# Projection stage of a transformer layer: order of VectorE's and the DMA queue's work between products

**Trace summary.** The page is one execution under the profiler, slowest core; times in us unless marked ns, Lnnn a source line. Parts: engine busy times, 40 slices in busy tenths (PEclk is TensorE's granted clock), DMA queues, the critical chain, the costliest instruction groups (busy, mean ns, idle before and its releaser), DMA issues. The chain is left out here.

```text
span 2716.2 us, 63954 instructions
## 1 busy us (share of the span) xinstructions
PE 2621.3 (97%) x27040; PEld 1163.4 (43%) x27040; DVE 1854.9 (68%) x3073; ACT 1633.2 (60%) x2593; POOL 1754.9 (65%) x903
## 2 busy tenths in 40 slices
PE   5989789999999999999999999999799999999999
PEld 4444333444444444344444344443244444444444
DVE  6878688888888888888888888888532342334231
ACT  2334318888888888888888888888632133213312
POOL 1666538999999999999999999999722120211110
PEclk9999889999999999999999999999899999999999
DMA  6556420111111111111111111110012111201110
GB/s 230 185 177 194 130 84 28 44 30 40 34 29 42 38 32 34 40 32 38 35 35 39 30 36 44 30 51 12 11 55 62 47 32 47 63 16 57 53 32 16
DMA packets 150650, 153.66 MB, mean 57 GB/s; under 512 B 53550, under 2 KB 115374, under 8 KB 149334
## 3 DMA queue, kind: packets, MB, share of 16 engines
q1 hardware_dynamic: 149496, 148.71, 17.8%
q10 hardware_dynamic: 868, 0.86, 0.1%
HBM read 99.16 MB, written 42.76 MB: 52 GB/s over the span
## 5 line engine op out<-in xcount | busy, mean ns | idle before, releaser
L1300 ACT ACTIVATE probs<-st_ps,sc 128x512 f32<-128x512 f32 x2048 | 1268.7, 687 | 259.2 <-PE st_ps L1486 252.6
L1327 DVE TENSOR_REDUCE block_max<-max_ps 128x1 f32<-128x512 f32 x1984 | 1253.6, 684 | 213.7 <-PE max_ps L1416 206.1
L1221 POOL TENSOR_TENSOR psum<-probs 128x1024 f32<-128x1024 f32 x448 | 1056.9, 2389 | 137.8 <-PE l_ps L1514 137.8
L1718 PE MATMUL y_ps<-w,gh 128*128 128x512 f16 x1536 | 332.8, 379 | 0.0
L1799 ACT ACTIVATE gf<-u_ps,b,sc 128x512 f32<-128x512 f32 x128 | 99.5, 778 | 360.3 <-PE u_ps L1708 329.7
L1233 POOL TENSOR_TENSOR psum<-psum,probs 128x1024 f32<-128x1024 f32 x128 | 301.0, 2392 | 0.0
L1776 DVE SCALAR_TENSOR_TENSOR gh<-gf,sc,gh 128x512 f16<-128x512 f32 x128 | 105.6, 830 | 261.1 <-ACT gh L1818 261.1
L1501 PE MATMUL o_ps<-probs,vst 128*32 128x512 f32 x2064 | 269.2, 594 | 0.0
L1501 PE MATMUL o_ps<-probs,values_or_outputs 128*32 128x512 f32 x2048 | 267.6, 592 | 0.0
L1514 PE MATMUL l_ps<-psum,ones 128*32 128x512 f32 x1808 | 236.0, 592 | 2.5 <-POOL psum L1221 2.3
L1718 PEld LDWEIGHTS y_ps<-w,gh 128*128 128x128 f16 x1536 | 150.3, 98 | 181.3
(11 more groups left out here) (157 smaller groups left out, 2785.8 us busy)
## 6 DMA issues: line engine op xcount, KB each, us to landing
keys_or_tokens<-in_L_cond_ff_w SPq DMA_DIRECT2D x16, 1024.0 KB, 7.5
inv_sum<-inverses SPq DMA_DIRECT2D x132, 64.0 KB, 2.0
v<-vt SPq DMA_DIRECT2D x8, 1024.0 KB, 5.8
keys_or_tokens<-in_x SPq DMA_DIRECT2D x8, 1024.0 KB, 8.1
out<-keys_or_tokens SPq DMA_DIRECT2D x7, 1024.0 KB, 4.2
o_hi<-ohl SPq DMA_DIRECT2D x33, 128.0 KB, 1.9
o_lo<-ohl SPq DMA_DIRECT2D x33, 128.0 KB, 1.9
adaw<-in_L_cond_ada_w SPq DMA_DIRECT2D x2, 2048.0 KB, 12.3
```

The source lines that it names most:

```text
L1221: pool.tensor_tensor(psum2[:, slot_of(u, j), heads, :], probs[:, k % NSLOT, heads, :], probs[:, (k + 1) % NSLOT, heads, :], ALU.add).then_ ...
L1300: act.activation(probs[:, kt % NSLOT, hd, :], st_ps[:, n % RING, :], ACT.Exp, scale=keep["sc"][:, C_ALPHA:C_ALPHA + 1]).then_inc(probs_rea ...
L1327: dve.reduce_max(block_max[:, par, j // NQ, j % NQ:j % NQ + 1], max_ps[:, slot, :], AX.X).then_inc(max_used, 1)
L1718: mm = pe.matmul(y_ps[:, t % 2, :], gh[:, gp, m, t * P:(t + 1) * P], keep["w2"][:, wp, m, :], start=n == 0 and m == 0, stop=n == 2 and m = ...
```

**Timings so far.**

| what | value |
|---|---|
| median of 3 runs | 2717.53 us |
| the profiled execution, its span | 2718.24 us, 2716.2 us |
| TensorE busy, of the span | 2621.3 us, 97% |
| VectorE, ScalarE, GpSimd busy | 68%, 60%, 65% |
| mean granted TensorE clock, of full speed | 0.986 |
| TensorE busy from 170 to 210 us (granted clock) | 33.54 us (0.87) |
| TensorE busy from 290 to 330 us (granted clock) | 28.77 us (0.83) |
| VectorE in chunk 2: bounds for the second norm begin, next table products begin | 150.01 us, 151.95 us |

**Task.**

```python
B, S, H, NH = 2, 2048, 512, 16          # two sequences of 2048 tokens, FF = 4 * H
h = ada_norm(x, cond, ln1_g, ln1_b, ada1_w, ada1_b)     # layer norm, then scale and shift
q, k, v = split_heads(h @ wq + bq), split_heads(h @ wk + bk), split_heads(h @ wv + bv)
q, k = apply_rotary(q, sin, cos), apply_rotary(k, sin, cos)
attn = softmax(q @ k.T / sqrt(HD))
x = x + merge(attn @ v) @ wo + bo
h = ada_norm(x, cond, ln2_g, ln2_b, ada2_w, ada2_b)
return x + gelu(h @ ff_w1 + ff_b1) @ ff_w2 + ff_b2
```

**Modification.** Four things are moved, none is taken away. The normalisation of a group is done in three pieces: the statistics after tile 3, the inverse deviations after tile 5, the subtraction and scaling after tile 7 (all three stood after tile 3). The two weight pieces of chunks 2 to 5 are split one at a time: the high parts on ScalarE after tiles 4 and 5, the low parts on VectorE after the values' tiles 1 and 2 (they stood at the end of the chunk, in chunk 5 both in the middle). In chunk 2, the bounds and scales that only the later stages need come after the last values' tile. The first attention unit's load is issued at the end of chunk 5, ahead of the store of its values, and the early blocks begin one tile sooner, with tile 4 of chunk 6. For chunks 0 to 5 VectorE takes the values' tiles 0 and 1 ahead of tiles 6 and 7, as before.

```diff
@@ -106,9 +106,19 @@
 
 def layer_norm_stats(dve, steps, src, stats, mv, var, tmp, rstd, passed):
 
+    token_stats(dve, steps, src, stats, passed)
+    inverse_deviations(dve, steps, stats, mv, var, tmp, rstd, passed)
+
+
+def token_stats(dve, steps, src, stats, passed):
+
     for t in range(TT):
         last = dve.bn_stats(stats[:, t, :], src[:, t, :])
     steps.then(last, passed)
+
+
+def inverse_deviations(dve, steps, stats, mv, var, tmp, rstd, passed):
+
     for t in range(TT):
         last = dve.bn_aggr(mv[:, t, :], stats[:, t, :])
     steps.then(last)
@@ -537,10 +547,12 @@
         FIRST, SPLIT_IN = 2, 4
         NT = 2 * FT
         PROD = 4
-        LAST_SPLIT = FIRST + SPLIT_IN - 1
+        SCALE_STEPS = 10
+        SPLIT_LOW_AFTER, SPLIT_HIGH_AFTER = (1, 2), (4, 5)
         HALVES = (range(FT // 2), range(FT // 2, FT))
+        EARLY_FROM = 4
         EARLY_LOADS = K_PIECES + GH + 2 * 3 + 2
-        places = [(c, tile, quarter) for c, tiles_of in ((NCH - 2, range(5, NT + TT)), (NCH - 1, range(NT + TT)))
+        places = [(c, tile, quarter) for c, tiles_of in ((NCH - 2, range(EARLY_FROM, NT + TT)), (NCH - 1, range(NT + TT)))
                   for tile in tiles_of for quarter in range(4) if quarter or tile < NT]
         EARLY = dict(zip(places, range(NR * NQ)))
 
@@ -615,8 +627,6 @@
                         at = (c + 1) * CH % S
                         sp.wait_ge(table_scaled, START + 2 * (c + 1))
                         load_tables(sp, d, tiles["table"], slice(at, at + CH), table_loaded)
-                    if c == NCH - 2:
-                        load_early()
                     for t in range(NT):
                         out = [rows_of(part, t) for part in d["qk"][t // FT]]
                         if splits(c) and t < 2:
@@ -634,6 +644,8 @@
                             n = c * (NT // 2) + t // 2 + 2
                             sp.wait_ge(piece_max_ready, n - 1)
                             load_piece(sp, n // PIECES, n % PIECES, n % 2)
+                    if c == NCH - 3:
+                        load_early()
                     sp.wait_ge(vt_ready, START + (c + 1) * TT)
                     sp.dma_start(d["v"][bass.ds(c * CH, CH), :].rearrange("(t p) n -> p t n", p=P), vt[:, :, :])\
                       .then_inc(v_stored, 16)
@@ -735,6 +747,21 @@
                     dve.wait_ge(x_loaded[par], START + (c - par + 2) * 8)
                     normalise_chunk(dve, steps, tiles, par, norm_ready, dve_passed)
 
+                def chunk_stats(c, par, steps):
+
+                    dve.wait_ge(x_loaded[par], START + (c - par + 2) * 8)
+                    token_stats(dve, steps, xs[par], tiles["stats"], dve_passed)
+
+                def chunk_deviations(steps):
+
+                    inverse_deviations(dve, steps, *(tiles[n] for n in ("stats", "mv", "var", "tmp", "rstd")), dve_passed)
+
+                def chunk_normalised(par):
+
+                    for t in range(TT):
+                        dve.tensor_scalar(xs[par][:, t, :], xs[par][:, t, :], tiles["mv"][:, t, 0:1], tiles["rstd"][:, t:t + 1],
+                                          ALU.subtract, ALU.mult).then_inc(norm_ready, 1)
+
 
                 def table_products(c, pair, odd):
 
@@ -786,13 +813,15 @@
                     order = [("tile", t) for t in range(NT)] + [("value", t) for t in range(TT)]
                     if c < NCH - 2:
                         order = order[:6] + order[8:10] + order[6:8] + order[10:]
+                    steps = Steps(dve, dve_step, START + (c + 2) * LN_STEPS)
                     for kind, t in order:
                         early_maxima(c, t if kind == "tile" else NT + t)
                         if kind == "value":
                             values(c, t)
-                            if t == 1 and c == LAST_SPLIT:
-                                for n in range(2):
-                                    split_low(c, par, n)
+                            if t in SPLIT_LOW_AFTER and splits(c):
+                                split_low(c, par, SPLIT_LOW_AFTER.index(t))
+                            if t == TT - 1 and c == FIRST:
+                                scale_rest()
                             continue
                         pair, odd = divmod(t, 2)
                         table_products(c, pair, odd)
@@ -801,12 +830,13 @@
                         if t == 1 and c == FIRST:
                             scale_weights()
                         if t == 3 and exists(c + 2):
-                            normalise(c + 2, par, Steps(dve, dve_step, START + (c + 2) * LN_STEPS))
+                            chunk_stats(c + 2, par, steps)
+                        if t == 5 and exists(c + 2):
+                            chunk_deviations(steps)
+                        if t == 7 and exists(c + 2):
+                            chunk_normalised(par)
                     if c == FIRST - 1:
                         most_of_pieces()
-                    if splits(c) and c != LAST_SPLIT:
-                        for n in range(2):
-                            split_low(c, par, n)
 
                 def split_low(c, par, n):
 
@@ -833,13 +863,18 @@
                     steps = Steps(dve, bound_step)
                     bounds = Bounds(dve, steps, tiles)
                     dve.wait_ge(ff_all_max_ready, 1)
-                    scale, unscale, sc = tiles["scale"], tiles["unscale"], keep["sc"]
                     bounds.of_weights(W_1, M_FF, 2)
                     bounds.of_products(B_G, M_FF, M_B1, 1, 1)
                     bounds.powers(W_1, W_2 + 1, TOP)
                     bounds.powers(B_G, B_G + 1, TOP)
 
                     dve.sem_inc(ff_scale_ready, 1)
+
+                def scale_rest():
+
+                    steps = Steps(dve, bound_step, SCALE_STEPS)
+                    bounds = Bounds(dve, steps, tiles)
+                    scale, unscale, sc = tiles["scale"], tiles["unscale"], keep["sc"]
                     bounds.of_norm(B_H2, 1)
                     bounds.powers(B_H2, B_H2 + 1, TOP)
                     scaled_norm_vectors(dve, keep, tiles, 1, B_H2)
@@ -893,14 +928,10 @@
                         high(c, t)
                         if t % FT == FT - 1 and exists(c + 1):
                             scale_table(c + 1, t // FT)
-                        if t == 4 and c == LAST_SPLIT:
-                            for n in range(2):
-                                split_high(c, par, n)
-                    if splits(c) and c != LAST_SPLIT:
-                        if c == FIRST:
-                            act.wait_ge(ff_scale_ready, 1)
-                        for n in range(2):
-                            split_high(c, par, n)
+                        if t in SPLIT_HIGH_AFTER and splits(c):
+                            if c == FIRST:
+                                act.wait_ge(ff_scale_ready, 1)
+                            split_high(c, par, SPLIT_HIGH_AFTER.index(t))
 
                 def split_high(c, par, n):
```

**Forecast.** It took TensorE, interrupted by VectorE and one load, to bound the kernel where the change acts. Gains of 4 + 2 + 6 + 2.5, about 15 us, reach the end: 2703 us, 2695 to 2712 eight times in ten.

**Outcome.** About level: a run takes 0.16% more time than it did.

The kernel after takes 2723.59 us (median of 20 runs), the kernel before 2718.45 us in 20 runs on the same chips. The ratio is 1.0016, with a 95% interval of 1.001 to 1.0022: slower by about 5 us, where 15 us less were forecast. The span of the profiled execution is 2720.8 us against 2716.2 us.

What follows compares the result with a forecast made beforehand.

Steps and rivals of the forecast that it cites:

- Step 1: Third group's 8.5 us wait for the values' results: would fall by about 4 us, its clock staying low.
- Step 2: Short waits for the values' results in the projection: would go or halve, about 2 us together.
- Step 3: The 4.6 us wait ahead of the seventh group's products and the slow stretch behind it: would end, about 6 us.
- Step 4: First attention unit's load: issued 5 us sooner, wanted 2.7 us sooner; net about 2.5 us, 8 to 9 us wait stays.
- The other side: Projection: stretched deviations and splits ahead of last products: new 3 to 4 us waits, four groups; 2723 us; slower 0.03.

**Why the prediction was wrong.**

The forecast was 2703 us, from four gains that sum to about 15 us. The kernel takes 2723.6 us, 5.1 us more than before. Groups are counted from 1 here: group 1 is chunk 0, the third group is chunk 2. "Pieces" are the three parts into which the normalisation was cut (statistics, inverse deviations, subtraction and scaling), "single splits" the weight splits made one at a time, "late bounds" the bounds moved to the end of the third group.

**The main cause.** Work was moved to where VectorE has no time to spare, in two places.
- The inverse deviations of the third group now come behind tile 5's products. With the normalisation of that group alone put back in one piece, the changed kernel took 2718.5 us instead of 2723.6, level with before (ratio 0.9999, interval 0.999 to 1.0008). This one place is worth the whole 5.1 us by which the kernel got slower.
- The weight splits of groups 3 to 5: one of the two in each now stands ahead of the group's last table products, where before both came after all of them (in group 6 both stood ahead, and now one does). With this part of the change alone the kernel took 2726.1 us against 2719.9, a ratio of 1.0024 (1.0014 to 1.0033): TensorE waits 2.36 us at the first tile of groups 5, 6 and 7 (before: none, none and 4.63 us), as VectorE waits 2.07 us for ScalarE's high part and takes 2.35 us for the low one before it makes the products that free the banks. In the changed kernel these waits are only 0.20, 0.20 and 0.56 us, but the subtraction, which stands behind the split, is late for the transposes and they wait 2.21 us. With the three pieces and nothing else of the change, groups 4 and 5 took 33.0 and 34.9 us; with the single splits, the late bounds and the early load besides they took 35.3 and 36.6, and the kernel 2723.6 us instead of 2720.0.

These do not simply add. The three pieces and nothing else of the change cost 1.3 us, inside the noise (2720.0 against 2718.7 us); outside the third group they win about 4 us over the whole normalisation once the splits are single (2718.5 against 2722.7 us). The three pieces, the load and the late bounds together without the single splits were not run, nor were the late bounds alone.

By the profiled executions the forecast's terms came out so: in the third group 4 us were to be won and 4.6 were lost; at the short waits 2 us were to be won, and group 2 won 3.2 while groups 4 and 5 lost 4.7; at the wait ahead of group 7 and at the load 8.5 us were to be won, and groups 6 to 8 won 4.7. Group 1 and attention took 1.2 and 3.1 us more, the rest 1.1 less, which makes the 4.6 us between the two spans.

**Step 1: the third group's wait would fall by about 4 us, as 1.9 us of subtraction and 2.0 us of bounds leave the place ahead of the values' copies.** This is the step that failed most. The wait grew from 8.5 to 12.2 us. The work did move, but the deviations' new place was put at nothing, and it is not. VectorE in the third group before, then after:

```profile
157.61 0.75 DVE L115 TENSOR_SCALAR var<-mv 128x4 f32<-128x4 f32 x1
158.40 1.08 DVE L117 TENSOR_SCALAR tmp<-var 128x4 int32<-128x4 int32 x1
...
173.03 2.72 DVE L749 SCALAR_TENSOR_TENSOR turned<-qk_ps,bias_qk,scaled_table 128x512 f32<-128x512 f32 x4
175.66 1.40 DVE L781 SCALAR_TENSOR_TENSOR vt<-v_ps,sc,row_bias 128x512 f32<-128x512 f32 x2
```

```profile
152.31 2.46 DVE L116 BATCH_NORM_STATS2 stats<-queries_or_h 128x6 f32<-128x512 f32 x4
166.25 2.73 DVE L776 SCALAR_TENSOR_TENSOR turned<-qk_ps,bias_qk,scaled_table 128x512 f32<-128x512 f32 x4 [11.47 <-POOL qhl L968]
168.89 0.37 DVE L123 BATCH_NORM_AGGREGATE mv<-stats 128x2 f32<-128x6 f32 x4
169.29 5.18 DVE L125 TENSOR_SCALAR var<-mv 128x4 f32<-128x4 f32 x1
...
177.84 1.41 DVE L808 SCALAR_TENSOR_TENSOR vt<-v_ps,sc,row_bias 128x512 f32<-128x512 f32 x2 [0.23 <-DVE rstd L134]
```

VectorE's table products of the third pair of tiles (4 and 5) cannot begin before GpSimd has finished the low parts of the first pair, at 166.35 us before and 166.21 us after. That is late because GpSimd stands still for 10 us or more behind its reduction over partitions. Its first instruction behind the reduction, in the kernel before:

```profile
157.19 2.26 POOL L924 TENSOR_TENSOR h<-hf,h 128x512 f16<-128x512 f32 x2 [11.11 <-issue]
```

Before, the deviations and the subtraction ran from 157.2 to 173.0 us. The 9.1 us of this up to 166.35 cost nothing, as the products could not begin anyway; 6.7 us delayed them. After, VectorE stood idle for 11.47 us, made the products, and did the deviations from 168.9 us on, with the values' copies waiting behind them until 177.84 us (175.66 before). So the copies came 2.2 us later, and TensorE, which the second group had let go 1.5 us sooner (161.15 instead of 162.64 us at the first values' products), waited 3.7 us longer. What the second group wins is lost again in this wait.

With the third group's normalisation alone whole again, the same wait is 3.88 us, 4.6 less than before: the forecast 4 us are there when the deviations keep their place. With the reduction left out and a copy in its place (each partition then scales by its own maxima), the changed kernel's third group fell from 48.8 to 38.3 us and the kernel to 2714.2 us: without GpSimd's pause the wait is 2.54 us in the same new order, so it is the pause that makes the new place costly. The kernel before was not run without the reduction, so what the old order would do without the pause is not shown. The trace of before has the pause (11.11 us), and the prediction did not use it.

**Step 2: the short waits at the values' copies would go or halve, 2 us.** This failed too, in groups 4 and 5, where the single splits were put at nothing. The second group's wait fell from 3.58 to 1.86 us, and its slow stretch went (24 products in 5.35 us, not 7.98), more than forecast; but two kernels with the same code there differ by 1.7 us. In groups 4 and 5 the waits became 1.65 and 0.80 us (none and 0.67 before), in group 6 the wait went (0.67 before), and new waits of 2.21 us at the transposes came to groups 5, 6 and 7. Groups 4 and 5 are 2.5 and 2.2 us longer.

**Step 3: the wait ahead of the seventh group and its slow stretch would end, 6 us.** The wait did fall from 4.63 to 0.56 us and 12 products took 2.76 us instead of 4.45. But the subtraction behind tile 7 was priced at 1.9 us by its row of before, where GpSimd was idle. In its new place it runs beside GpSimd's rotation of the last pair:

```profile
294.12 5.06 DVE L762 TENSOR_SCALAR xs<-xs,mv,rstd 128x512 f32<-128x512 f32 x4
```

At 5.06 us it is late for the transposes, which wait 2.21 us in each of groups 5, 6 and 7 (0.88 us in groups 2 and 3), and in group 7 the products between the transposes run slowly again (12 in 4.16 us). The sixth group is 3.6 us shorter; groups 7 and 8, which hold the slow stretch and the load's gain as well, are together only 1.1 us shorter.

The Trainium skill, page "SBUF — State Buffer", section "Who interferes with whom", says that a VectorE instruction in a two-port mode and a GpSimd instruction contend for a shared pair of ports, which the one that issues first holds for its whole instruction, and that a VectorE instruction with both inputs in SBUF contends with a GpSimd instruction that reads SBUF. The traces agree in both directions: the four parts of the subtraction take 1.27 us each beside GpSimd's instructions of about 1.3 us and 0.5 us alone, and in the kernel with the single splits alone two of GpSimd's rotation instructions take 4.6 us beside a split and 2.5 us by themselves. The table products, with one input in PSUM, took 0.7 us beside GpSimd as well as alone. No row names the mode in which the subtraction ran, and VectorE was also held for longer than one instruction of GpSimd (12.73 us across five, in the last section).

**Step 4: the early load, net 2.5 us.** The mechanism was right, the size was not: alone it gave 2719.0 against 2719.9 us, a ratio of 0.9997 with 1 in its interval. Its issue came 4.9 us sooner as forecast, but it took 1.5 us longer from issue to use, which left 0.7 us. The wait was to stay at 8 to 9 us, and alone it was 8.5; but 9.3 us less the 2.5 forecast is 6.8, so the prediction's two numbers did not fit each other. In the changed kernel the wait is 5.8 us, in part because TensorE comes to it later, by the 2.2 us at the transposes and the slow products behind them.

**The other side.** The forecast's strongest way to be slower (deviations stretched by GpSimd, splits ahead of the last products making waits of 3 to 4 us in four groups, 2723 us) named the time that came; slower at all had a chance of 0.03. Its split part is in kind what the run with the splits alone shows, at 2.4 us per wait and in three groups; in the changed kernel these waits are 0.6 us at most. The stretching happened to the subtraction (5.06 us for 1.9) more than to the deviations, and it did not have the third group's lost overlap. So that its number came is partly luck. The single splits in groups 3 to 5 stood in it and in no term of the forecast's own sum.

**What stays open.** Of the 4.6 us between the two profiled spans, 3.1 us are in attention, whose code is the same. About 1.6 us of it stand in its first 14 us: the low clock lasts to about 409 us after and to about 404 us before, from starts at 395.4 and 393.5 us. Another 1.0 us stands at its end, where TensorE waits 10.58 us for VectorE's normalised tokens instead of 9.59: VectorE was held there in one instruction for 12.73 us (the rows are in the last section). For the first of these, the windows of the kernel after, then before (us; busy time of TensorE, its weight loads, VectorE, ScalarE, GpSimd; granted clock; DMA share; GB/s) show it in the clock column, where 0.50 is 1.2 GHz and 1.00 is 2.4 GHz:

```profile
393.00:400.00 7.00, 4.61 (x36) 1.00 (x36) 4.26 (x9) 0.00 (x0) 5.02 (x2) 0.50 0.46 137
400.00:410.00 10.00, 10.00 (x76) 2.61 (x76) 6.80 (x12) 1.38 (x3) 1.95 (x1) 0.55 0.25 65
```

```profile
393.00:400.00 7.00, 6.49 (x48) 1.35 (x48) 6.13 (x12) 0.00 (x0) 6.89 (x2) 0.50 0.65 187
400.00:410.00 10.00, 10.00 (x116) 3.23 (x116) 7.64 (x14) 3.95 (x7) 0.07 (x1) 0.80 0.07 21
```

The attention of the six other kernels took 1554.8 to 1556.0 us with the same code, so a part of the 3.1 us is scatter between executions. The long hold stands in one of the six too, the one with the third group's normalisation whole again (10.57 us of waiting, 1556.0 us). Whether the change adds to it was not settled.

**What to carry to other kernels.**

Before work is moved away from a place where it seems to delay something, see what the engine would do there instead: the part of it that fills a wait for a slower engine is free there (9.1 of 15.8 us here) and can cost its full time wherever else it is put. Price a moved instruction by what the neighbouring engine does at the new place, not by its row at the old one: the subtraction went from 1.9 to 5.06 us. And splitting a lump in two to shorten one long wait (4.63 us) put a short one (2.36 us) into two groups that had none.

**What the runs showed of the hardware.**

A reduction over partitions on GpSimd of 0.42 us was followed by 10.4 us (11.1 us before) in which GpSimd did nothing; a copy in its place by 1.2 us. The reduction also began 3.6 us after its input was there (4.5 us before), the copy 0.1 us after.

A VectorE instruction of four elements per partition can be held for as long as GpSimd has instructions in a row. One `var` step took 5.18 us and ended at 174.47 us, when GpSimd ran out of work at 174.44. In attention one such step took 12.73 us, to 1948.93 us, across five whole instructions of GpSimd in a row:

```profile
1936.20 12.73 DVE L131 SCALAR_TENSOR_TENSOR tmpC<-rstdC 128x4 f32<-128x4 f32 x1
1938.41 9.29 POOL L1252 TENSOR_TENSOR psum<-probs 128x1024 f32<-128x1024 f32 x4
...
1947.62 1.29 POOL L1277 TENSOR_TENSOR of<-o_sb,inv_sum 128x512 f32<-128x512 f32 x1
1948.96 0.16 DVE L133 TENSOR_TENSOR tmpC<-tmpC,varC 128x4 f32<-128x4 f32 x1
```

In the same place the kernel before got its small steps in between GpSimd's instructions, one per 2.3 us. Alone such a step takes 0.16 us. Beside GpSimd's shorter instructions of the projection it took 1.08 to 1.20 us where GpSimd had one in every gap (before, 158 to 171 us).

The clock behind a wait is not the same each time: behind three waits of 2.36 us the same 12 products took 4.1 to 4.5 us in the kernel with the single splits alone (granted clock 0.61 to 0.66), and 2.77, 2.77 and 4.45 us (1.00, 1.00 and 0.59) in the changed kernel with the normalisation whole again.
